# Residual rows added to the output accumulation by TensorE transposes in place of f32 products with an identity

## The diff under test

The products in `residual` are issued with the transpose flag set. Operands, destination, shapes and the start and stop flags stay as they are; the transposes too add to the open accumulation.

```diff
                         nc.tensor.matmul(y_bank(h, m)[:, g * GR:g * GR + r], resid[h][0:r, g, m * P:(m + 1) * P],
-                                         ident[0:r, 0:r], start=g == 0 and (h == 1 or m == 0), stop=False,
-                                         skip_group_check=True)
+                                         ident[0:r, 0:r], is_transpose=True, start=g == 0 and (h == 1 or m == 0),
+                                         stop=False, skip_group_check=True)
```

## What the kernel has to compute

```python
h = tok(x, W, b, cls_token, pos_enc)             # (16, 37, 256)
h = h + attn(layernorm(h), wq, wk, wv, wo)
h = h + ffn(layernorm(h), ...)                   # the last sum is what the change touches
# ffn: top 2 of 8 experts by softmax(x @ gate_w.T), weights rw
d1 = einsum('enr,efr->enf', einsum('nd,erd->enr', x, A1), B1) * 2.0     # d3 likewise
act = silu(x @ w_gate.T + d1) * (x @ w_up.T + d3)
out = einsum('ne,enf->nf', weight, act) @ w_down.T
out = out + einsum('ne,enr,edr->nd', weight, einsum('enf,erf->enr', act, A2), B2) * 2.0
```

## Where the time went without the edit

| | |
|---|---|
| time, median of 3 | 155.26 us (155.0 to 155.37) |
| profiled execution's own time | 155.06 us |
| its span | 153.3 us |
| TensorE products busy | 142.6 us, 93%, 936 instructions |
| TensorE weight loads busy | 126.2 us, 82%, 936 instructions |
| VectorE busy | 91.7 us, 60% |
| ScalarE busy | 61.1 us, 40% |
| GpSimd busy | 35.9 us, 23% |
| granted TensorE clock | 1.0 of full speed |

### One profiled run, no edit

How to read it: one execution, slowest core, us unless ns; L and a number is a source line. 1 busy time by engine, 2 the same in 40 slices (tenths; PEclk the granted TensorE clock), 3 DMA queues, 4 the chain that set the end, 5 groups by cost and what they waited for, 6 DMA issues and landing times. The chain is left out here.

```text
span 153.3 us, 2557 instructions
## 1 busy us (share of the span) xinstructions
PE 142.6 (93%) x936; PEld 126.2 (82%) x936; DVE 91.7 (60%) x241; ACT 61.1 (40%) x141; POOL 35.9 (23%) x54
## 2 busy tenths in 40 slices
PE   6979989999999989999999979889999999999972
PEld 2766876578789989999799968769999999999950
DVE  0045988789766989983677599626132342234552
ACT  3028569933368112495122332347204225134010
POOL 2002510200082632130323300065040514405000
PEclk9999999999999999999999999999999999999999
DMA  5999997000000000000000000000001000000002
GB/s 154 350 394 421 410 416 293 2 0 0 4 0 2 0 4 0 0 0 4 0 0 2 4 0 0 0 2 4 0 0 59 0 0 4 0 0 2 0 0 99
DMA packets 3884, 10.09 MB, mean 66 GB/s; under 512 B 416, under 2 KB 1952, under 8 KB 3872
## 3 DMA queue, kind: packets, MB, share of 16 engines
q1 hardware_dynamic: 3872, 9.93, 17.1%
HBM read 9.32 MB, written 0.61 MB: 65 GB/s over the span
## 5 line engine op out<-in xcount | busy, mean ns | idle before, releaser
L791 DVE TENSOR_TENSOR act_ring<-bank,act_ring 128x222 f32<-128x222 f32 (+1 forms) x32 | 14.8, 463 | 35.8 <-PE bank L985 35.7
L492 ACT ACTIVATE act_ring<-bank 128x222 f32<-128x222 f32 (+1 forms) x32 | 13.4, 417 | 44.1 <-PE bank L985 41.9
L358 POOL TENSOR_TENSOR act_ring<-act_ring,weight 128x222 f32<-128x222 f32 (+1 forms) x15 | 13.2, 883 | 56.8 <-DVE act_ring L791 43.4
L983 PE MATMUL bank<-slot_r_hi,ffn_hi 128*128 128x222 f32 (+1 forms) x64 | 20.5, 320 | 1.2 <-DVE act_ring L791 0.8
L983 PE MATMUL bank<-xT_hi,ffn_hi 128*128 128x222 f32 (+1 forms) x64 | 20.3, 316 | 1.2 <-DVE act_ring L791 0.6
L984 PE MATMUL bank<-xT_lo,ffn_hi 128*128 128x222 f32 (+1 forms) x64 | 19.4, 303 | 0.0
L984 PE MATMUL bank<-slot_r_lo,ffn_hi 128*128 128x222 f32 (+1 forms) x64 | 19.4, 303 | 0.0
L985 PE MATMUL bank<-slot_r_hi,ffn_lo 128*128 128x222 f32 (+1 forms) x64 | 19.4, 303 | 0.0
L985 PE MATMUL bank<-xT_hi,ffn_lo 128*128 128x222 f32 (+1 forms) x64 | 19.3, 302 | 0.0
L983 PE MATMUL bank<-mixr_hi,ffn_hi 128*128 128x222 f32 (+1 forms) x48 | 14.8, 309 | 0.9 <-DVE mixr_lo L802 0.9
L594 DVE TENSOR_TENSOR ffn_lo<-ffn_raw,ffn_hi 128x384 fp32r<-128x384 f32 x24 | 15.2, 671 | 0.0
(11 more groups left out here) (163 smaller groups left out, 308.9 us busy)
## 6 DMA issues: line engine op xcount, KB each, us to landing
ffn_raw<-ffn_w SPq DMA_DIRECT2D x8, 576.0 KB, 12.4
front_sb<-front SPq DMA_DIRECT2D x6, 239.0 KB, 4.4
x_sb<-x SPq DMA_DIRECT2D x1, 555.0 KB, 7.6
valout<-value_w SPq DMA_DIRECT2D x1, 512.0 KB, 5.9
qkw_raw<-qk_w SPq DMA_DIRECT2D x2, 256.0 KB, 6.2
rest<-rest_w SPq DMA_DIRECT2D x1, 392.0 KB, 8.1
x_sb<-x SPq DMA_DIRECT2D x1, 370.0 KB, 6.8
out<-yT SPq DMA_DIRECT2D x2, 185.0 KB, 1.9
```

Of the source, the lines that this page charges most:

```text
L358: nc.gpsimd.tensor_tensor(at, at, weight[h][:, 1, :], ALU.mult).then_inc(act2w, 1)
L492: nc.scalar.activation(act_ring[:, n % 2, slot, 0:TOK[n // FT]], up_bank(n, 0), ACT.Silu).then_inc((silu1, silu2)[slot], 1)
L791: nc.vector.tensor_tensor(at, up_bank(n, 1), at, ALU.mult).then_inc((act1, act2)[slot], 1)
L983: nc.tensor.matmul(dst, w[0], x[0], start=start, stop=False, skip_group_check=open_bank)
```

## Expected

The prediction took TensorE, busy for 93% of the span, as the only engine affected: 155.26 - 1.09 (second half) - 0 (first half) = 154.2 us, range 153.6 to 155.0.

## On the chip

Change in run time: -0.71%.

The changed kernel takes 154.13 us (median of 6 runs, 153.93 to 154.35), against 155.31 us before (median of 6, 154.62 to 155.54): ratio 0.9929, 95% interval 0.9909 to 0.9948. By the medians it is 1.18 us, 0.7%, faster. The profiled execution took 153.93 us, its span is 152.1 us; before it was 153.3.

What follows compares the result with a forecast made beforehand.

Steps and rivals of the forecast that it cites:

- Reading the cost off other transposes: Second half's residual group: eight transposes priced at 1.18 us from the weight-spreading ones, against 2.27 us, saving 1.09 us.
- the strongest way to the other side: Second half's last eight transposes, adding into an open accumulation, take 0.4 us each, group 3.2 us, time 156.2 us; little chance.
- Two records against one: Residual group on TensorE: native f32 products recorded twice (second half: eight calls, 16 products), transposes once each.
- The first half's saving does not arrive: TensorE's 0.63 us wait for VectorE before 54.23 us grows by the 0.39 us saved and eats it.
- The second half's saving arrives whole: After 110 us TensorE's one sizeable wait, 0.9 us, shifts with its own products; the 1.09 us saving reaches the end.

## Review

### Why the prediction was right

It forecast 154.2 us and 154.13 was measured. The main cause of the 1.18 us: each native f32 product with the identity is two records on TensorE, each with its own weight load, and a transpose is one. In the second part of the images (370 tokens), at 107.7 us, the eight calls held TensorE's stream for 2.27 us before and 1.17 us after, 1.10 us less, and nothing behind them had slack. The remaining 0.08 us lies within the spread of the runs (154.62 to 155.54 before). With the transposes in that half alone the kernel took 154.12 us; with them in the first half alone it took 155.23 us, against 155.36 before.

**Reading the cost off other transposes: right, though one reason given for doubt was mistaken.** The prediction took the eight transposes of the same shapes that spread the weights, 1.18 us; the new ones took 1.17 us. As the strongest way to the other side, with a small chance, it named that adding to an open sum would hold each one longer and bring the time to 156.2 us. In the changed kernel these transposes don't add: they are the first to write their columns, and the later products add on top. So 1.17 us says nothing of adding. Issuing the group twice, so that the second eight do add, does: four that wrote took 0.61 us, and the two fours that added 0.62 and 0.61 us. In all the second eight cost 1.23 us on the engine and 1.21 us in the time. So adding has no price that can be seen in these runs. The Trainium skill, PSUM — Partial Sum Buffer, rule 2 of The four PSUM rules, says that an fp32 transpose sets the `has_written` bit of what it writes. That bit lets a later product without the start flag add there, and the products behind the transposes here do.

**Two records against one: right, and a record became a little cheaper too.** The prediction took the native product as recorded twice. Between full groups (111 rows) native records start 0.11 us apart, so a call costs 0.22 us, and transposes start 0.09 to 0.10 us apart. So most of the gain is the halved number of records, and a smaller part is that each one holds the stream for less; its weight load takes 139 ns where it was 192, but whether that is what shortens it was not tested. The Trainium skill, TensorE: Matmul & The Clock Gate, Terms, calls the transpose mode four times faster for FP32. The measurement decides, and it shows less: the group became 2.27 / 1.17 = 1.9 times faster in the second half and 0.82 / 0.31 = 2.6 times in the first.

**The first half's saving does not arrive: right, though its size was off.** The step took the ratio of the second half, 1.18/2.27, for the first half's 0.82 us and got a saving of 0.39 us; 0.51 us was measured. The second half has two short groups of 37 rows, which cost extra time in either form, and the first half has none, so its ratio is better. The saving entered the sum as zero, so the total did not suffer. TensorE's wait at 54 us grew from 0.63 to 1.12 us, by 0.49. The wait ends with a gated product on VectorE, and VectorE is occupied up to that product with work that the residual does not release. Here are two lines of its timeline before the change, and the timeline after it, 0.05 to 0.06 us earlier and otherwise the same:

```profile
52.72 1.16 DVE L802 TENSOR_TENSOR mixr_lo<-mix_ring,mixr_hi 128x222 fp32r<-128x222 f32 x1
53.80 0.38 DVE L791 TENSOR_TENSOR act_ring<-bank,act_ring 128x222 f32<-128x222 f32 x1
...
50.93 1.81 DVE L594 TENSOR_TENSOR ffn_lo<-ffn_raw,ffn_hi 128x384 fp32r<-128x384 f32 x2
52.66 1.16 DVE L802 TENSOR_TENSOR mixr_lo<-mix_ring,mixr_hi 128x222 fp32r<-128x222 f32 x1
53.74 0.37 DVE L791 TENSOR_TENSOR act_ring<-bank,act_ring 128x222 f32<-128x222 f32 x1
```

With the first half's native products issued three times, 1.78 us more on TensorE, the kernel took 156.18 us, 0.8 to 1.0 us more than before: 0.79 us went into the wait, whose slack from start to start is 0.80 us.

**The second half's saving arrives whole: right.** Between 107 and 147 us of the kernel before, VectorE is busy for 14.1 of 40 us and TensorE for 39.1, and no new wait opened when TensorE ran ahead by 1.1 us; the 0.9 us wait in the final chain hangs on TensorE's own last products and came earlier with them, at its old length.

**The clock played no part.** The granted clock was 1.00 of full speed, the upper level of 2.4 GHz, from 49 to 56 us and from 106 to 111 us of both kernels, so at both groups. TensorE was busy with products up to each group and went on with products behind it, and no fall is seen.

### What to carry to other kernels

An f32 product with an identity, used to turn rows round or to put them into an f32 sum, can be issued as a transpose with the same operands and flags; count the records in the trace, two per native f32 product and one per transpose, to see what is saved. Price it by the transposes that already stand in the trace with the same shapes, including their odd last group; a ratio of the two forms taken from a group with a short member doesn't hold for one without. Then look, group by group, for the next wait of TensorE and ask whether its releaser depends on the group: if it does not, a saving only widens that wait, however busy the engine is on average.

### What the runs showed of the hardware

A transpose of the short last group (37 rows, 37 columns) holds the stream longer than one of a full group (111 rows, 111 columns). These are lines of the changed kernel's timeline of TensorE, taken in narrow windows inside the second group (start us, us, what; lines with a count of 2 or 3 begin at the first of them):

```profile
107.62 0.45 PE L1202 MATMUL bank<-ident_r,resid 111*128 111x111 f32 x3
...
107.72 0.35 PE L1202 MATMUL bank<-ident_r,resid 111*128 111x111 f32 x2
...
107.81 0.26 PE L1202 MATMUL bank<-ident_r,resid 111*128 111x111 f32 x1
...
108.00 0.25 PE L1202 MATMUL bank<-ident_r,resid 37*128 37x37 f32 x1
...
108.18 0.31 PE L1202 MATMUL bank<-ident_r,resid 111*128 111x111 f32 x1
```

Full ones with a full one before them start 0.09 to 0.10 us apart. The short one starts 0.19 us after its forerunner, and the next full one 0.18 us after it. The one behind that takes longer as well:

```profile
108.33 0.35 PE L1202 MATMUL bank<-ident_r,resid 111*128 111x111 f32 x2
...
108.42 0.44 PE L1202 MATMUL bank<-ident_r,resid 111*128 111x111 f32 x2
...
108.61 0.25 PE L1202 MATMUL bank<-ident_r,resid 37*128 37x37 f32 x1
```

It starts 0.15 us after its forerunner (108.18 to 108.33), and then the distance is 0.09 us again. The second short one starts 0.19 us after its forerunner, and the product of the tile follows 0.18 us behind it (108.79). That is why four transposes without a short one took 0.31 us and eight with two short ones 1.17 us. The native form has the same trait: before the change its first short call began 0.20 us after the record before it, where records of full groups lie 0.11 us apart.

```profile
108.23 0.28 PE L1202 MATMUL bank<-ident_r,resid 111*128 111x111 f32 x1
...
108.43 0.41 PE L1202 MATMUL bank<-ident_r,resid 37*128 37x37 f32 x2
```

What in the change of size costs the extra time was not tried.

VectorE's subtraction for `mixr_lo` took 1.16 us at 52.7 us. The seven others of its shape (128x222) took 0.37 to 0.39 us each, all while GpSimd had no recorded work; during this one GpSimd worked on the rotation (52.28 to 53.57). The weight splits of line 594 say the same less evenly: those with no work of GpSimd beside them took 0.54 to 0.55 us, six of the eight with such work 0.93 to 1.34 us, and the other two 0.55 us. The excess of the subtraction, about 0.8 us, is as much as the slack that TensorE had there before the change, 0.80 us from start to start. So, as an estimate, with the subtraction at its usual length TensorE's wait would all but have gone. VectorE would still have been only just in time, so that a saving in the first half would have opened a wait anew. That GpSimd's work is the cause was not tested here.
